# Routing stage of a graph network with experts: inverse root, residual sum and running counts on VectorE

**Profiler page.** One profiled execution on the slowest core, in us unless ns is written; L12 is line 12 of the kernel. 1 busy time (PEld: TensorE's weight loads), 2 busy tenths in 40 slices (PEclk: granted clock), 3 DMA queues, 4 the chain that ended last, 5 costly groups with the idle time before them and its releaser, 6 DMA issues. The chain is left out here.

```text
span 7344.8 us, 125896 instructions
## 1 busy us (share of the span) xinstructions
PE 3584.5 (49%) x20372; PEld 3321.0 (45%) x20373; DVE 3030.7 (41%) x9014; ACT 826.3 (11%) x1849; POOL 3775.8 (51%) x3806
## 2 busy tenths in 40 slices
PE   6444344444444434454443444444443443759999
PEld 5333333333343333443333333333333333759998
DVE  6333333333333333453333333333333335555665
ACT  4000000000000000030000000000000002544444
POOL 2544444444444445465444444444444443667787
PEclk9666666666666666676666666666666666559999
DMA  5222222222222222222222222222222221744554
GB/s 159 79 69 71 71 69 71 71 72 69 69 70 72 72 69 72 59 91 73 70 71 69 70 71 72 69 69 69 71 71 72 69 70 45 171 92 76 78 77 76
DMA packets 371980, 559.27 MB, mean 76 GB/s; under 512 B 137057, under 2 KB 266753, under 8 KB 371778
## 3 DMA queue, kind: packets, MB, share of 16 engines
q0 software_dynamic: 190848, 449.23, 23.4%
q1 hardware_dynamic: 141090, 87.80, 5.1%
q10 hardware_dynamic: 39968, 21.44, 1.2%
HBM read 477.60 MB, written 80.47 MB: 76 GB/s over the span
## 5 line engine op out<-in xcount | busy, mean ns | idle before, releaser
L841 POOL DMA_INDIRECT c_messages<-h,c_indices x2996 | 2833.3, 946 | 2998.1 <-DVE c_indices L921 2144.4
L888 PE MATMUL c_partial<-c_onehot,c_messages 128*128 128x128 f32 x12504 | 2261.6, 351 | 3449.3 <-issue 2053.4
L888 PEld LDWEIGHTS c_partial<-c_onehot,c_messages 128*128 128x128 f32 x12504 | 2092.3, 258 | 3614.8 <-issue 2215.7
L939 DVE TENSOR_TENSOR sums<-sums,c_partial 128x256 f32 x3126 | 1317.6, 421 | 3698.8 <-remote 1957.7
L906 DVE TENSOR_SCALAR c_onehot<-iota,edge_dst,edge_w 128x128 f32<-128x128 f32 x3136 | 1110.3, 354 | 0.0
L827 ACT ACTIVATE sums<-c_z,columns 128x192 f32 x256 | 93.6, 416 | 5752.3 <-issue 5752.3
L1878 PE MATMUL ffn_ps<-ffn_xT,ffn_w_tile 128*128 128x256 f32 x1680 | 382.3, 381 | 0.0
L1837 POOL DMA_INDIRECT out<-ffn_result,ffn_table x210 | 335.0, 1595 | 91.2 <-issue 54.4
L1878 PEld LDWEIGHTS ffn_ps<-ffn_xT,ffn_w_tile 128*128 128x128 f32 x1680 | 312.7, 191 | 38.6
L1820 POOL DMA_INDIRECT ffn_rows<-tokens,ffn_table x218 | 237.0, 1087 | 67.9 <-issue 64.0
L1530 POOL DMA_INDIRECT table<-rt_entry,rt_slot x196 | 206.1, 1051 | 99.8 <-issue 55.7
(11 more groups left out here) (185 smaller groups left out, 2626.3 us busy)
## 6 DMA issues: line engine op xcount, KB each, us to landing
c_messages<-h ACTq DMA_DIRECT2D x8320, 1.0 KB
c_messages<-h SPq DMA_DIRECT2D x8320, 1.0 KB
c_messages<-h,c_indices POOLq DMA_INDIRECT x2996
pi_x<-in_x SPq DMA_DIRECT2D x14, 896.0 KB
h<-pi_h ACTq DMA_DIRECT2D x14, 896.0 KB
rt_x<-in_x SPq DMA_DIRECT2D x14, 896.0 KB
out<-rt_x SPq DMA_DIRECT2D x14, 896.0 KB
tokens<-rt_tokens SPq DMA_DIRECT2D x14, 896.0 KB
```

The source lines that it names most:

```text
L841: pool.indirect_dma_start(messages[:, k, :], None, source, bass.IndirectOffsetOnAxis(ap=indices[:, k:k + 1], axis=0)).then_inc(s_message[k ...
L888: last = pe.matmul(partial[:, k % TURN_BANKS, g * P:(g + 1) * P], messages[:, slot, g * P:(g + 1) * P], onehot[:, k % TURN_ONEHOTS, :], st ...
L939: dve.tensor_tensor(where, where, partial[:, k % TURN_BANKS, 0:C].rearrange("p (g n) -> p g n", g=CG), ALU.add).then_inc(s_added, 1)
```

**Starting point.**

- time, median of 3 runs (lowest to highest): 7353.75 us (7347.01 to 7361.95)
- the profiled execution's own time, its span: 7346.48 us, 7344.8 us
- granted clock of TensorE, mean: 0.689
- L1590 (x1, once a group) x14, first and last start: 6249.9 and 6524.8 us
- two starts of L1590 next to each other: 6436.95 and 6453.28 us
- expert stage's first chain step: 6605.08 us
- instruction queue q8, 6240 to 6600 us: 10 packets, 0.16 MB

**Reference program.**

```python
def _layernorm(x, axis=-1, eps=1e-05):
    m = jnp.mean(x, axis=axis, keepdims=True)
    v = jnp.var(x, axis=axis, keepdims=True)
    return (x - m) / jnp.sqrt(v + eps)

# _L0_gnn_ref, 12500 nodes x 256, 200000 edges: two graph convolutions, then
        h = _bn(h, bn2_g, bn2_b)
        return jax.nn.relu(h + residual)          # residual = _layernorm(x)
# _L0_ffn_ref, E = 8, K = 2
        xn = (x - mu) * jax.lax.rsqrt(var + EPS) * gamma + beta
        logits = jnp.einsum('bsd,de->bse', xn, Wr) + br
        top_vals, top_idx = jax.lax.top_k(logits, K)
        w = jax.nn.softmax(top_vals, axis=-1)
        ...
    x = x + _L0_gnn_ref(_layernorm(x, axis=-1), edge_index, edge_weight, ...)
    x = x + _L0_ffn_ref(_layernorm(x, axis=-1)[None], ...)[0]
```

**Modification.** The power of -1/2 moves from one GpSimd instruction to VectorE, as a first guess from the bits and three Newton steps. The sum of rows and normalized input is written back to PSUM, and x1 is made in four pieces, each from a bank of PSUM. VectorE keeps running counts of a group's tiles in `before_tile`, eight places of which the last carries over to the next group, and TensorE counts with two products (before, 1 + 6 + 7). Where a product's operands are of type float32 the trace shows two passes for each.

```diff
@@ -1227,6 +1227,10 @@
             over_chunks(pool, relu)
 
 
+ROOT_GUESS = float(0x5F3759DF)
+ROOT_STEPS = 3
+
+
 def route_tokens(nc, d, t):
 
 
@@ -1248,7 +1252,8 @@
         beta_wide = turned[:, 0, :].rearrange("p (k n) -> p k n", k=CG)
         br = sb("br", [P, G, E], F32)
         bias = sb("bias", [P, G, E], F32)
-        minus_half = sb("minus_half", [P, G], F32)
+        guess = sb("guess", [P, G], I32)
+        root = sb("root", [P, G], F32)
         logits = sb("logits", [P, G, E], F32)
         top = sb("top", [P, G, E], F32)
         which = sb("which", [P, G, E], U32)
@@ -1258,8 +1263,7 @@
         slots_of = sb("slots_of", [P, G, E], F32)
         chosen = sb("chosen", [P, 2, G, E], F32)
         both = sb("both", [P, G, E], F32)
-        of_group = sb("of_group", [P, E], F32)
-        carried = sb("carried", [P, E], F32)
+        before_tile = sb("before_tile", [P, G + 1, E], F32)
         place = sb("place", [P, G, E], F32)
         picked = sb("picked", [P, 2, G, E], F32)
         slot_f = sb("slot_f", [P, 2, G], F32)
@@ -1335,7 +1339,7 @@
         def _(sp):
             def load(g):
                 if g >= 2:
-                    sp.wait_ge(s_x1, g - 1)
+                    sp.wait_ge(s_x1, (g - 1) * BANKS)
                 sp.dma_start(x[:, g % 2, :, :], x_view[:, g * G:(g + 1) * G, :]).then_inc(s_x[g % 2], 16)
 
             load(0)
@@ -1385,7 +1389,7 @@
 
                 act.wait_ge(s_x[g % 2], 16 * (g // 2 + 1))
                 if g >= 2:
-                    act.wait_ge(s_x1, g - 1)
+                    act.wait_ge(s_x1, (g - 1) * BANKS)
                 if g == 0:
                     act.wait_ge(s_node_down, 1)
                 for j in range(G):
@@ -1428,7 +1432,7 @@
                     ratio_of(g - 1)
                 second_norm(g)
             ratio_of(N - 1)
-            act.wait_ge(s_read, N * BANKS)
+            act.wait_ge(s_x1, N * BANKS)
             for e in range(E):
                 act.wait_ge(weights[e], 32)
                 a, b = e * EXPERT_WORDS, (e + 1) * EXPERT_WORDS
@@ -1446,7 +1450,7 @@
                 for j in range(G):
                     if j % 2 == 0 and g > 0:
 
-                        pe.wait_ge(s_read, (g - 1) * BANKS + j // 2 + 1)
+                        pe.wait_ge(s_x1, (g - 1) * BANKS + j // 2 + 1)
                     for k in range(CG):
                         last = pe.transpose(ps_y[:, j // 2, j % 2, k * P:(k + 1) * P], y[:, k, j * P:(j + 1) * P],
                                             t["ident"][:])
@@ -1458,12 +1462,9 @@
                 pe.wait_ge(s_both, g + 1)
                 pe.matmul(ps_c[:, 0:G * E], t["before"][:], both[:].rearrange("p g e -> p (g e)"),
                           start=True, stop=False)
-                for j in range(1, G):
-                    pe.matmul(ps_c[:, j * E:G * E], t["ones"][:],
-                              both[:, 0:G - j, :].rearrange("p g e -> p (g e)"), start=False, stop=False)
-                for j in range(G):
-                    last = pe.matmul(ps_c[:, j * E:(j + 1) * E], t["ones"][:], carried[:], start=False, stop=j == G - 1)
-                last.then_inc(s_place, 1)
+                pe.wait_ge(s_before, g + 1)
+                pe.matmul(ps_c[:, 0:G * E], t["ones"][:], before_tile[:, 0:G, :].rearrange("p g e -> p (g e)"),
+                          start=False, stop=True).then_inc(s_place, 1)
 
             def logit(g, j):
                 n = g * G + j
@@ -1510,34 +1511,21 @@
         def _(pool):
             pool.iota(experts_i[:], [[0, G], [1, E]], base=0, channel_multiplier=0).then_inc(s_const, 1)
             pool.iota(token_i[:], [[P, G]], base=-GROUP * P, channel_multiplier=1).then_inc(s_const, 1)
-            pool.memset(minus_half[:], -0.5).then_inc(s_const, 1)
-            pool.memset(carried[:], 0.0).then_inc(s_const, 1)
+            pool.memset(before_tile[:, G, :], 0.0).then_inc(s_const, 1)
             pool.iota(tile_i[:], [[1, L]], base=0, channel_multiplier=0).then_inc(s_const, 1)
-            pool.wait_ge(s_const, 5)
-
-            def power(g):
-                pool.wait_ge(s_scaled_var, g + 1)
-                var = moments[:, g % 2, :, 1]
-                pool.tensor_tensor(var, var, minus_half[:], ALU.pow).then_inc(s_rstd, 1)
-
-            def scatter(g, first, end):
+            pool.wait_ge(s_const, 4)
+
+            def scatter(g):
 
                 b = g % SLOT_BUFS
-                if first == 0:
-                    pool.wait_ge(s_entry, g + 1)
-                for n in range(first, end):
+                pool.wait_ge(s_entry, g + 1)
+                for n in range(2 * G):
                     j, c = divmod(n, 2)
                     pool.indirect_dma_start(d["table"], bass.IndirectOffsetOnAxis(ap=slot[:, b, c, j:j + 1], axis=0),
                                             entry[:, b, c, j, :], None).then_inc(s_scatter[b], 16)
 
             for g in range(N):
-                if g >= 2:
-                    scatter(g - 2, 0, G)
-                power(g)
-                if g >= 2:
-                    scatter(g - 2, G, 2 * G)
-            scatter(N - 2, 0, 2 * G)
-            scatter(N - 1, 0, 2 * G)
+                scatter(g)
             for b in range(SLOT_BUFS):
                 pool.wait_ge(s_scatter[b], 16 * 2 * G * len(range(b, N, SLOT_BUFS)))
 
@@ -1554,7 +1542,7 @@
             stats_of = t["node_stats"][:].rearrange("p (n s) -> p n s", s=2)
             dve.scalar_tensor_tensor(node_down[:], stats_of[:, :, 0], -1.0, stats_of[:, :, 1],
                                      ALU.mult, ALU.mult).then_inc(s_node_down, 1)
-            dve.wait_ge(s_const, 5)
+            dve.wait_ge(s_const, 4)
             dve.tensor_copy(experts[:], experts_i[:]).then_inc(s_const2, 1)
             dve.wait_ge(s_const2, 1)
             dve.tensor_scalar(slots_of[:], experts[:], float(NODES_PAD), None, ALU.mult).then_inc(s_const2, 1)
@@ -1579,20 +1567,22 @@
                     first, end = bank * 2, min(bank * 2 + 2, G)
                     dve.wait_ge(s_res, g * G + end)
                     dve.wait_ge(s_turned, g * G + end)
-                    dve.tensor_tensor(residual[:, u, first:end, :], ps_y[:, bank, 0:end - first, :],
-                                      residual[:, u, first:end, :], ALU.add).then_inc(s_read, 1)
+                    both_parts = ps_y[:, bank, 0:end - first, :]
+                    dve.tensor_tensor(both_parts, both_parts, residual[:, u, first:end, :], ALU.add).then_inc(s_sum, 1)
 
                 if g >= 2:
                     dve.wait_ge(s_x1_stored[u], 16 * (g // 2))
                     dve.wait_ge(s_token, (g - 1) * G)
                 dve.wait_ge(s_x[u], 16 * (g // 2 + 1))
-                dve.wait_ge(s_read, (g + 1) * BANKS)
-                dve.scalar_tensor_tensor(x1[:, u, :, :], residual[:, u, :, :], 0.0, x[:, u, :, :], ALU.max,
-                                         ALU.add).then_inc(s_x1, 1)
+                for bank in range(BANKS):
+                    first, end = bank * 2, min(bank * 2 + 2, G)
+                    dve.wait_ge(s_sum, g * BANKS + bank + 1)
+                    dve.scalar_tensor_tensor(x1[:, u, first:end, :], ps_y[:, bank, 0:end - first, :], 0.0,
+                                             x[:, u, first:end, :], ALU.max, ALU.add).then_inc(s_x1, 1)
 
             def variances(g):
                 u = g % 2
-                dve.wait_ge(s_x1, g + 1)
+                dve.wait_ge(s_x1, (g + 1) * BANKS)
                 for j in range(G):
                     dve.bn_stats(stats[:, j, :], x1[:, u, j, :]).then_inc(s_stat, 1)
                 for j in range(G):
@@ -1600,7 +1590,17 @@
                     dve.bn_aggr(moments[:, u, j, :], stats[:, j, :]).then_inc(s_aggr, 1)
                 dve.wait_ge(s_aggr, (g + 1) * G)
                 var = moments[:, u, :, 1]
-                dve.tensor_scalar(var, var, 1.0 + EPS, EPS * EPS, ALU.mult, ALU.add).then_inc(s_scaled_var, 1)
+                link(dve.tensor_scalar(var, var, 1.0 + EPS, EPS * EPS, ALU.mult, ALU.add))
+
+                link(dve.tensor_scalar(guess[:], var.bitcast(I32), 1, None, ALU.logical_shift_right))
+                link(dve.tensor_scalar(guess[:], guess[:], -1.0, ROOT_GUESS, ALU.mult, ALU.add))
+                y = guess[:].bitcast(F32)
+                for n in range(ROOT_STEPS):
+                    link(dve.scalar_tensor_tensor(root[:], y, -0.5, var, ALU.mult, ALU.mult))
+                    link(dve.tensor_tensor(root[:], root[:], y, ALU.mult))
+                    if n < ROOT_STEPS - 1:
+                        link(dve.scalar_tensor_tensor(y, root[:], 1.5, y, ALU.add, ALU.mult))
+                dve.scalar_tensor_tensor(var, root[:], 1.5, y, ALU.add, ALU.mult).then_inc(s_rstd, 1)
 
             def shift_down(g):
 
@@ -1633,6 +1633,14 @@
                 dve.wait_ge(s_chain, n[0])
                 dve.tensor_tensor(both[:], chosen[:, 0, :, :], chosen[:, 1, :, :], ALU.add).then_inc(s_both, 1)
 
```

(26 more changed lines are left out.)

**After the run.** The edit hardly moved the run time (+0.28%).

The change made the kernel slower: 7374.17 us (median of 18 runs, 7361.94 to 7385.83) against 7353.48 us (median of 18 runs), a ratio of 1.0028 with a 95% interval of 1.0021 to 1.0036. That is 20.7 us. The prediction was 7327 us, in a range of 7300 to 7352.

A forecast was written before the change was run, and what follows sets the result against it. No engine was taken to be busy throughout: VectorE, TensorE and ScalarE hand work to each other. The terms 10 - 19 - 15 - 3 = -27 us gave 7327 us, range 7300 to 7352.

The forecast's parts named there:

- VectorE's sum: Group loop: Newton +2.3, running counts +1.7, less 0.4, 1.5 and 1.9, plus 0.5 for x1 pieces: +0.7 us a group.
- undisturbed group: Group loop before the change: one undisturbed pair of x1 starts lies 16.3 us apart, against 21.1 us a group.
- the later shift: Group loop: the shift, behind Newton steps, choice and running counts, comes 2.7 us later than before.
- the waits for nothing named, 68 us: Routing stage: 11 stalls, 68.2 us, taken for TensorE program fetches; 30% fewer instructions remove 3, about 19 us.
- the shorter count: TensorE's side of the group loop: shorter counting of tiles hides or saves perhaps 15 us more.
- 1.5 us of work removed: GpSimd in each group: its power goes, which takes 1.51 us and for which VectorE idles 1.46 us.
- The tail: Behind the group loop: the last group's wait for its counts saves 3 us.
- the strongest rival: Group loop: VectorE's 3.6 us more work sets the period, stalls stay; about 7375 us; slower was given 0.10.

**Why the prediction was wrong.**

**The main cause.** The kernel after is 20.7 us slower because the move of the root to VectorE changed the order in which GpSimd issues its scatters. A group's 14 scatters were issued two groups late, as seven, a power of 1.5 us, and seven; now they are one unbroken batch of 17.4 us, right behind the slots. From about the sixth scatter of such a batch on, what TensorE has finished reaches VectorE late, mostly about when the batch ends: in a typical group the logits were shown as done at 6454.1 us and taken at 6463.2, the batch ending at 6462.9. So the groups run in series, 17.9 us of batch and 6.9 us of choice, counts and slots, 24.8 us. Eleven of the 13 steps from group to group take 24.4 to 26.4 us now. Before, six of them took 25 to 29 us and the others 12 to 18.5, and the mean was 21.15. With the order of the scatters alone put back, and all else of the change kept, the kernel took 0.9992 of the time before (0.9981 to 1.0003) against 1.0028 for the change. The break counts, not the place: with the batch right behind its slots, but with a pause behind the first seven, the kernel took 0.9980 (0.9967 to 0.9994); with the batch two groups late and unbroken, 1.0022 (1.0011 to 1.0032), both on another chip and against the kernel before there.

**What was right: VectorE's sum.** The prediction put VectorE's side at +0.7 us a group: eleven Newton instructions 2.3 us (measured 2.2), running counts 1.7 (measured 1.6), four x1 pieces a little dearer than one (2.21 against 2.03 us), the wait of 1.9 us for the counting products gone (gone). With all scatters moved behind the loop the period, the time from one group to the next, was 15.8 us, under the 16.3 that the prediction took for an undisturbed group before (the shortest there, but for the first, took 15.9). That this work and the later shift cost nothing that shows is confirmed by the run that kept it and restored the order of the scatters.

**The step that failed: the waits for nothing named, 68 us, read as fetches of TensorE's program.** The profile names what ends an engine's wait; in 11 waits of ScalarE before it names nothing. The prediction took 30% of TensorE's instructions away and with them 19 us of these waits, because the number of packets on the instruction queue was about that of the waits. That was a likeness of two counts. It also counted ScalarE's waits alone: VectorE had 44.8 us more of the kind, in 5 waits. With the scatters moved behind the loop the instruction queues still worked, in 7 packets of 16 KB on that queue and 15 of 8 KB on the other, and no wait of this kind was left on ScalarE or VectorE, at 15.8 us in each of twelve groups. So the waits came with the scatters, not with fetches. The Trainium skill, on the page Runtime: NRT & Kernel Launch, section Instruction fetch mechanics, says that instructions come in blocks of 16 KiB while the engine works on the ones before, and that this is mostly hidden; the 16 KB packets and the missing stall agree with it, the 8 KB ones of the other queue do not show it. In the sum, the loop's three terms, +10 us for VectorE, -19 for stalls and -15 for the shorter count, make -24 us; +29 us were measured.

**The step left out: what else moved with the power.** The diff's part for GpSimd was priced as 1.5 us of work removed. It also changed when the scatters are issued, from two groups late and in halves to at once and whole; this term was put at nothing, without a reason. GpSimd's own load fell, from 19.3 us a group (14 scatters, one every 1.26 us, and 1.7 for the power) to 17.6, and still its last batch ended 367 us behind the first x1, where it was 343 before.

**The tail.** It was to save 3 us, by the last group's shorter count. From the last x1 to the end of the list of tiles it became 5 us shorter; how much of that is the count was not taken apart, since late signals lie in this stretch too.

**The other side.** The sentence on the strongest rival gave 7375 us, and 7374 was measured; but for another reason, so this was luck. It had VectorE's longer chain set the period while stalls stayed as they were. VectorE's chain did not matter, and the stalls did not stay: in sum ScalarE and VectorE waited for nothing named about as long as before (137 us against 145), but the waits now stand in nearly every group, ahead of the choice that the next batch waits for.

**What stays open.** Why a run of scatters holds signals up is not shown. The trace models the ends of products: the Trainium skill, on the page Perfetto Trace Analysis, section Summary: the profiler window per engine type, has the end of a TensorE instruction as an estimate, and hides the signal's way. So it can be that the products themselves end late, or only their signals. TensorE is not all of it: VectorE paused 27 times, up to 1.3 us, between instructions of its own that wait for nothing (20.4 us in all), and not once in the kernel before or with the scatters behind the loop. Nor is it shown that the power of 1.5 us did as a break what an idle wait does, since in the kernel before VectorE had four waits of 9.4 to 10.9 us across seven scatters that came right behind a power. The bulk stores are not the cause: with both of them moved behind the loop the period was still 23.2 us, against 23.4. It was not tried with scatters of another size, nor with pauses of a chosen length or after fewer than seven. In the message stages, ahead of routing, VectorE waits 1977.3 us for nothing named beside 2996 indirect transfers of GpSimd (1957.7 before); whether that is the same thing was not tried.

**What to carry to other kernels.**

When an instruction leaves a queue, look at what it stood between, and at what its wait put off: taking 1.5 us of power from GpSimd reordered its scatters, and that cost 20.7 us. Waits that the profile ascribes to nothing named are not explained by a count that fits; one run with the suspected neighbour moved out of the loop (here 23.4 to 15.5 us a group) shows who causes them and how much there is to win. Their sum is no measure: here it was a little smaller in the slower kernel. Where GpSimd issues long batches of indirect transfers beside a tight exchange between TensorE and the others, break the batch: seven, a wait on a signal that comes anyway, seven gave 0.9980 of the time before, where the unbroken batch gave 1.0028.

**What the runs showed of the hardware.**

- With an unbroken run of 14 indirect scatters from GpSimd (each 0.96 us, one every 1.26), VectorE waited up to 10.3 us for what TensorE had finished. The lateness began at about the sixth scatter and ended, in nine of twelve groups, within 2.6 us of the run's end; a pause of 1.7 us let the logits through. In one such group VectorE's linked instructions still came every 0.20 us, but in the loop of the kernel after as a whole VectorE paused 27 times, up to 1.3 us, between instructions that wait for nothing, and never with the scatters behind the loop.
- It does not need busy DMA engines: with a DMA share of 0.19 a tile of the last group before took 5 to 8 us instead of 1.2. And busy DMA engines are not enough: at 206 GB/s and a share of 0.64, without scatters, neither VectorE nor ScalarE waited for anything unnamed.
- The granted clock was 0.50 to 0.54 in all these stretches, the lower of the two levels (1.2 GHz) nearly throughout, so it explains no difference between them.
